# Attention started ahead of the experts, with the second tile's projection in the y bank

### Which function is being tuned?

```python
xn = layernorm(x)                                    # x: 32 x 256 x 128
q, k, v = xn @ Wq.T + bq, xn @ Wk.T + bk, xn @ Wv.T + bv     # 16 heads of 8
q, k = rope(q), rope(k)
attn = softmax(q @ k.T / sqrt(8))
att = (attn @ v) @ Wo.T + bo
# experts: 32 of width 64, each token takes 4 (2 of 4 groups first), all are computed
scores = sigmoid(xn @ router.T)
idx, w = grouped_top4(scores + router_bias); w = 2.5 * w / sum(w)
mixed  = sum over the 4 chosen e of w_e * down_e(silu(gate_e xn) * up_e xn)
shared = shared_down(silu(shared_gate xn) * (shared_up xn))
y = x + att + mixed + shared
```

### Which lines change?

The expert work begins 4 steps ahead of attention and no longer 8. Its pauses, seven spread from step 18 to 66, become six, five of them among steps 1 to 10. The filler products stay in three steps and go in seven. The second tile's four projection columns are made one at a time at steps 2, 3, 5 and 7 into `y_bank`, and are turned in the slots `WB[2:4]`, which hold the routing weights later; those two slots are loaded at step 9. Rounding moves to steps 8 and 10, the selects to 11 to 15 and 20 to 22, the routing of the second tile by 4 steps. On VectorE the maximum of a step now comes behind the gate step. The expert chain has 10 slots instead of 8, and a value head is 9 columns wide instead of 16.

```diff
-VW = 16
+VW = HD + 1
-FIRST = -8
-PAUSES = range(18, 74, 8)
+FIRST = -4
+PAUSES = (1,2,4,6,10,69)
 QM_SLOTS = 6
 FILL = 3
-FILL_STEPS = range(-7, 3)
-PROJECT_STEPS = (-3, -1)
-ROUND_STEPS = (1, 3)
+FILL_STEPS = (-3,-2,-1)
+PROJECT_STEPS = (2,3,5,7)
+ROUND_STEPS = (8,10)
+GATED_FIRST = range(0, 200)
-ROUTE_STEP = 6
+ROUTE_STEP = 10
-CHAIN = 8
-WEIGHT_LAG = 5
+CHAIN = 10
+WEIGHT_LAG = 4
 DOWN_LAG = 6
 Y_STEP = 46
-W_STEPS = (0, 30)
-SELECT_STEP = 4
+W_STEPS = (4,30)
+SELECT_STEPS = (11,12,13,14,15,20,21,22)
+SPREAD_STEP = 9
...
-        late = PT[:, 0:2, :].rearrange("p s (k t) -> p (s k) t", k=2)
-        first_rope = chain[:, 4:8, :]
+        first_rope = chain[:, CHAIN - 4:CHAIN, :]
+        late = WB[:, 2:4, :, :].rearrange("p w k t -> p (w k) t")
...
                 if s == W_STEPS[0]:
-                    for w in range(WIDE_SLOTS):
-                        spread(w)
+                    spread(0)
+                    spread(1)
                     spread_heads(2)
+                if s == SPREAD_STEP:
+                    spread(2)
+                    spread(3)
...
+            def project_late(col):
+                x1, x2 = x_cols(T, 2 * T)
+                w1, w2 = wa_cols(col * D, D)
+                wait(pe, late_done, col)
+                pe.matmul(YB[:, :], w1, x1, start=True, stop=False)
+                pe.matmul(YB[:, :], w2, x1, start=False, stop=False)
+                pe.matmul(YB[:, :], w1, x2, start=False, stop=True).then_inc(proj_done, 1)
...
                 if s in PROJECT_STEPS:
-                    project(1, PROJECT_STEPS.index(s))
+                    project_late(PROJECT_STEPS.index(s))
...
             for s in STEPS:
                 q = half(s)
-                if s % 2 == 0 and 0 <= s // 2 < AP:
+                if s % 2 == 0 and 0 <= s // 2 < AP and s not in GATED_FIRST:
                     maxima(s // 2)
                 if 0 <= s - FIRST < ROUTE_PARTS - 1:
                     route(0, s - FIRST + 1)
-                route_late(s - ROUTE_STEP)
                 if 0 <= q < 2 * MU:
                     (times_up if q % 2 else gated)(q // 2)
+                if s % 2 == 0 and 0 <= s // 2 < AP and s in GATED_FIRST:
+                    maxima(s // 2)
+                route_late(s - ROUTE_STEP)
```

More of the change, by code:

```diff
@@ L154, in turns_at @@
         uses += [("w", i) for i in range(NT) if W_STEPS[i] == s]
-        if 0 <= s - SELECT_STEP < 2 * GROUPS:
-            uses.append(("select", s - SELECT_STEP))
+        uses += [("select", n) for n in range(2 * GROUPS) if SELECT_STEPS[n] == s]
         c, r = divmod(s - PV_STEP - 6, 8)
@@ L398, in spread @@
                     sp.wait_ge(w2_done, 2)
+                    if w >= 2:
+                        sp.wait_ge(qk2_done, 2 * NT)
                 pairs = wide[i, 2 * p:2 * p + 4, :].rearrange("(n e) t -> e n t", e=2)
@@ L486, in project @@
                 pe.wait_ge(x1_done, i + 1)
-                if i:
-                    pe.wait_ge(sel_used, 4)
-                    wait(pe, late_done, 2 * n)
                 for swapped in range(2):
                     w1, w2 = wa_cols((2 * n + swapped) * D, D)
-                    out = SCP[:, swapped * T:(swapped + 1) * T] if i else QKB[2 * n + swapped][:, :]
+                    out = QKB[2 * n + swapped][:, :]
                     pe.matmul(out, w1, x1, start=True, stop=False)
@@ L582, in scores @@
                     pe.wait_ge(m_in[u % 2], 16 * (u // 2 + 1))
-                if a == 0:
-                    pe.wait_ge(late_done, 4)
-                elif a == AP - 3:
+                if a == AP - 3:
                     pe.wait_ge(mx_used, AP)
@@ L588, in scores @@
                 else:
-                    pe.wait_ge(p_done, a - 1 if a > AP - 3 else a)
+                    wait(pe, p_done, a - 1 if a > AP - 3 else a)
                 for kb in range(QB):
@@ L661, in down @@
                     pe.wait_ge(wd_in, 16)
+                    pe.wait_ge(late_done, 4)
                 if e:
@@ L733, in round_qk, with keep_late @@
                 act.activation(qk1[:, n, :], late[:, 2 * n, :] if i else ropesum[n], ACT.Copy).then_inc(qk1_done, 1)
[L735 to L739, removed]
+            def keep_late(col):
+                act.wait_ge(proj_done, 4 + col + 1)
+                act.activation(late[:, col, :], YB[:, :], ACT.Identity, bias=bias[:, col:col + 1]).then_inc(late_done, 1)
             def keep_selected(n, f):
@@ L773, in exponentials @@
                 act.wait_ge(s_done, a + 1)
-                if a == 0:
-                    act.wait_ge(qk2_done, 2 * NT)
                 wait(act, pv_done, a // 2 - 1)
@@ L791, in tanh @@
                     act.wait_ge(xt_done, NT)
-                if 4 <= m < CHAIN:
+                if CHAIN - 4 <= m < CHAIN:
                     act.wait_ge(qk2_done, 2)
@@ L883, in rest_qk, with rope_late @@
                 pool.tensor_tensor(qk2[:, n, :], late[:, 2 * n, :] if i else ropesum[n], raw(qk1[:, n, :]), ALU.subtract).then_inc(qk2_done, 1)
[L885 to L892, removed]
+            def rope_late(n, k):
+                pool.wait_ge(late_done, 2 * n + k + 1)
+                place = late[:, 2 * n + k, :].rearrange("p (b l) -> p b l", b=NB)
+                pool.tensor_tensor(place, place, (cos, sin)[k], ALU.mult).then_inc(turned, 1)
+                if k:
+                    pool.wait_ge(turned, 3 * n + 2)
+                    pool.tensor_tensor(late[:, 2 * n, :], late[:, 2 * n, :], late[:, 2 * n + 1, :], ALU.add).then_inc(turned, 1)
             def route_late(r):
@@ L947, in _ @@
                         pool.wait_ge(routed[1], ROUTING)
-                    rope_late(PROJECT_STEPS.index(s))
+                    rope_late(*divmod(PROJECT_STEPS.index(s), 2))
                 if s in ROUND_STEPS:
```

### Where does the old version spend its time?

One profiled execution on the slowest core, in us unless ns is written; L12 is line 12 of the kernel. 1 busy time (PEld: TensorE's weight loads), 2 busy tenths in 40 slices (PEclk: granted clock), 3 DMA queues, 4 the chain that ended last, 5 costly groups with the idle time before them and its releaser, 6 DMA issues.

```text
span 188.8 us, 3584 instructions; the slowest of 8 cores (185.9 to 188.8 us)
## 1 busy us (share of the span) xinstructions
PE 169.0 (90%) x970; PEld 110.8 (59%) x970; DVE 111.5 (59%) x250; ACT 90.6 (48%) x149; POOL 76.0 (40%) x73
## 2 busy tenths in 40 slices
PE   0089899997999989999999999999999999999963
PEld 0087678884555556665677566567657656755422
DVE  2548997357357656887568475577755756644012
ACT  0384767553245654564354363455435445535421
POOL 8537611897651445429391025222322224322000
PEclk9999999999699999999999999999999999999998
DMA  3896012008949303130100096540039500000001
GB/s 96 206 324 246 6 36 52 0 14 172 247 85 298 82 1 125 36 110 7 41 1 0 18 227 171 122 126 3 9 89 218 120 3 3 1 0 1 3 0 56
DMA packets 9986, 15.83 MB, mean 84 GB/s; under 512 B 1584, under 2 KB 4528, under 8 KB 9840
## 3 DMA queue, kind: packets, MB, share of 16 engines
q1 hardware_dynamic: 8720, 14.59, 29.5%
q10 hardware_dynamic: 1248, 1.02, 2.0%
HBM read 13.31 MB, written 0.66 MB: 74 GB/s over the span
## 4 chain that ended last, share of the span: by engine, by line
PE 82%; DVE 5%; issue 5%; DMA 4%; ACT 2%; ACTq 0%; DVEq 0%
PE y_bank L667 16%; PE max_banks L573 10%; PE misc_bank L606 8%; PE score_banks L591 7%; PE gate_bank L455 5%; PE up_bank L455 4%; DMA tab<-table 4%; PE up_bank L457 4%; PE up_bank L456 4%; PE gate_bank L457 4%; PE gate_bank L456 4%; PE y_bank L451 3%; PE misc_bank L618 2%; PE misc_bank L533 2%; PE misc_bank L451 2%
## 5 line engine op out<-in xcount | busy, mean ns | idle before, releaser
L1102 DVE TENSOR_REDUCE MX<-max_banks 128x4 f32<-128x1024 f32 x32 | 39.2, 1225 | 42.8 <-PE max_banks L573 42.8
L929 POOL TENSOR_TENSOR chain<-chain,WB 128x512 f32<-128x512 f32 x32 | 40.8, 1282 | 54.1 <-DVE chain L1139 40.4
L778 ACT ACTIVATE PT<-score_banks 128x1024 f32<-128x1024 f32 x30 | 30.7, 1022 | 25.5 <-PE score_banks L591 25.5
L667 PE MATMUL y_bank<-chain,wd 128*128 128x512 f32 x68 | 35.7, 611 | 0.0
L794 ACT ACTIVATE chain<-gate_bank 128x512 f32<-128x512 f32 x34 | 20.3, 597 | 29.1 <-PE gate_bank L457 27.7
L1133 DVE SCALAR_TENSOR_TENSOR chain<-chain,gate_bank 128x512 f32<-128x512 f32 x34 | 23.1, 680 | 4.7 <-ACT chain L794 4.7
L1139 DVE SCALAR_TENSOR_TENSOR chain<-chain,up_bank 128x512 f32<-128x512 f32 x34 | 23.2, 682 | 4.3 <-PE up_bank L457 2.9
L573 PEld LDWEIGHTS max_banks<-KS,QM 96*128 96x128 f32 x128 | 17.9, 189 | 8.2 <-issue 7.3
L573 PE MATMUL max_banks<-KS,QM 96*128 96x256 f32 x128 | 22.0, 294 | 0.8 <-ACT NM L766 0.4
L455 PE MATMUL up_bank<-xs,wm 128*128 128x512 f32 x34 | 21.6, 635 | 0.9 <-ACT V L760 0.5
L591 PE MATMUL score_banks<-QM,KS 97*128 97x512 f32 x60 | 19.3, 402 | 0.0
(11 more groups left out here) (177 smaller groups left out, 235.2 us busy)
## 6 DMA issues: line engine op xcount, KB each, us to landing
WB<-wide SPq DMA_DIRECT2D x32, 256.0 KB, 4.8
stage<-moe_w SPq DMA_DIRECT2D x2, 768.0 KB, 10.3
QM<-QS SPq DMA_DIRECT2D x32, 48.0 KB
wd<-moe_w SPq DMA_DIRECT2D x1, 1088.0 KB, 16.7
WB<-moe_w SPq DMA_DIRECT2D x1, 640.0 KB, 11.8
y<-x_all SPq DMA_DIRECT2D x4, 128.0 KB, 1.7
PT<-attn_w SPq DMA_DIRECT2D x1, 336.0 KB, 8.0
x_all<-x SPq DMA_DIRECT2D x1, 256.0 KB, 4.8
```

The source lines that it names most:

```text
L667: pe.matmul(YB[:, :], wd[:, e, :], chain[:, m % CHAIN, :], start=(e == 0), stop=(e == KINDS - 1)).then_inc(d_done, 1)
L778: act.activation(PT[:, a % 4, :], score_bank(a)[:, :], ACT.Exp, scale=1.0 / float(np.sqrt(np.float32(HD)))).then_inc(p_done, 1)
L929: pool.tensor_tensor(chain[:, m % CHAIN, :], chain[:, m % CHAIN, :], WB[:, w % WIDE_SLOTS, r % 2, :], ALU.mult).then_inc(c_done, 1)
L1102: v.tensor_reduce(MX[:, u % 2, 2 * hp:2 * hp + 2, :], MXP[:, :].rearrange("p (h q c) -> p h q c", h=2, q=QB), AX.X, ALU.max, negate=True). ...
```

### How long did it take before?

| | |
|---|---|
| median of 3 runs | 190.95 us (lowest 190.48) |
| profiled execution, its own time | 190.87 us |
| its span (slowest core, core 0) | 188.8 us |
| spans of the 8 cores | 185.9 to 188.8 us |
| mean granted TensorE clock by core | 0.986 to 1.000 |
| busy: PE, DVE, ACT, POOL | 169.0, 111.5, 90.6, 76.0 us |
| chain of work that ended last: PE | 82% of the span |
| the same chain: DVE, issue, DMA, ACT | 5%, 5%, 4%, 2% |

### Faster or slower?

Faster: a run takes 3.3% less time than it did.

The changed kernel takes 185.34 us (lowest 184.20) in place of 190.95 us. The ratio to the kernel before is 0.967, 95% interval 0.960 to 0.974: faster by about 6.3 us. The ratio leaves out one execution of the changed kernel (201.51 us) in which two cores had a clock of 0.85; the two medians alone differ by 5.6 us.

The account below looks back on a forecast made before the run. The prediction took TensorE to bound the kernel. From 190.95 us it subtracted 4.7 for filler and 1.5 for the tail and added 2 for idling and clock: 186.75 us, given as 186.7, range 184.0 to 190.8 us.

Parts of the forecast that it names:

- The rival: Filler steps: filler only lies in waits and the gain is earlier attention; putting filler back costs under 1.5 us; no chance given.
- Filler at 4.7 us: Filler steps: seven of ten groups go, each worth 0.67 us of TensorE's time, if real work takes their place: 4.7 us gained.
- Tail at 1.5 us: End of attention: down products 31 to 33 move behind the last product with V, about 1 us returns: 1.5 us gained.
- 2 us for idling and clock at the start of attention: Attention steps 0 to 10: TensorE idles 4 to 5 us; net of earlier idling and clock loss, 2 us is charged.
- Moving gates between steps "saves nothing in itself": Between steps: with TensorE as the bound, moving gates, projections and selects saves nothing in itself.
- Ten slots at a few tenths: Expert chain: ten slots save a few tenths of a microsecond.
- narrower value heads at nothing: Product with V: narrower value heads stream the same 256 columns and save nothing.
- The way to the other side: Steps 8 and 10: GpSimd's late rope delays ScalarE; TensorE idles 4 us more, lower clock costs 3: 194 us; slower 0.05.

### Why was the prediction right, and which steps missed?

The prediction was 186.7 us with a range of 184.0 to 190.8 us; 185.34 us was measured. The direction is right, the gain was 6.3 us and not 4.2 us, and three of the steps were off. That the time lies inside the range is in part luck: the gains of filler and tail were taken 2.6 us too large, while a charge of 2 us that wasn't due and a gain that wasn't foreseen made up for about 4.6 us the other way.

**The main cause** is that TensorE, which bounds the kernel, has less work ahead of the last product with V: seven filler groups are gone and three down products lie behind it. With these two parts alone put into the kernel before, the stretch from the first gate product to the last product with V fell from 159.9 to 154.5 us; the whole change brought 152.7 us. So 5.4 of 7.2 us come from them. In time the two parts together brought 3.4 us by the ratio (interval 1.8 to 5.0 us), as on six of the eight cores of that kernel's profile the clock also fell. The rival, that filler only lay in waits and the earlier attention was the gain, fails: the filler put back into the changed kernel lengthened the stretch by 3.6 us.

**Filler at 4.7 us: mechanism right, size too large.** Seven of the ten filler groups were counted as 4.7 us. Without them the kernel before took 187.54 against 190.63 us, and its stretch was 2.7 us shorter: the groups had taken 4.35 us of TensorE, and 1.4 us of waits opened in their place (among them the wait for the gate's VectorE step, 2.0 us in place of 1.1, and a wait of 0.5 us for the up's, where there was none). Put back into the changed kernel, the same filler costs 3.6 us in the stretch. I had counted nearly all of its time as gain.

**Tail at 1.5 us: mechanism right, too large by the trace.** Three down products were to move behind the last product with V. With three pauses at the end and nothing else, the last product with V in the kernel before came 2.5 us earlier and the end grew from 7.2 to 8.85 us: 0.9 us net. In time it was 0.8% (interval 0.35 to 1.3%, so 0.7 to 2.5 us), which doesn't tell 0.9 from 1.5 us. I had taken 1 us as the price of the longer end; it is 1.6 to 1.7 us. The prediction also reads four down products directly ahead of the last product with V. That row holds four matmuls, and a down product is two of them (68 for 34 units), so it was two down products; the sum doesn't use this.

**2 us for idling and clock at the start of attention: the wrong step.** The prediction had TensorE idle 4 to 5 us in attention's steps 0 to 10 and then lose clock. The idling came, the clock loss didn't. TensorE idled 3.5 to 3.7 us in these steps, which took 14.5 to 14.7 us; before it was 1.7 us in 22 us. But over the whole stretch idle time only rose from 4.3 to 4.7 us up to 5.8 to 6.3 us, and with filler and tail alone changed in the kernel before it already stood at 5.8 to 6.0 us. So that rise belongs to the filler and is in its 2.7 us; the early start of attention moved waits about and added some 0.2 us. And from 20 to 50 us the granted clock was 1.00 on all eight cores of the changed kernel's profile, where two of eight before had 0.95 and 0.94, one of them the slowest core. What that cost is the difference between their time from the first gate product to the first scores, 39.0 us, and that of the others, 37.3 to 37.7 us: 1.4 us. The same shows across the profiles: between 20 and 50 us the clock fell on 12 of 40 cores of the five kernels in which attention starts late, and on one of 40 cores of the five in which it starts early. So the term wasn't a loss of 2 us but a small gain. An estimate of it for the slowest core: the 7.2 us of the stretch less 1.7 us for the longer end leave 5.5 us of the measured 6.3 us, and the other 0.8 us would be this clock. The Trainium skill, page "TensorE: Matmul & The Clock Gate", section "Part 1: The HAM clock gate (the "warmup" mystery)", gives two levels, 2.4 GHz and half of it. The trace agrees: with the early pauses moved to later steps, a window of 4 us in which TensorE did nothing shows a granted clock of 0.50.

**Moving gates between steps "saves nothing in itself": failed.** With one pause moved from step 10 to step 70, so that gates fall on even attention steps and not on odd ones, the changed kernel was 7 us slower by the ratios, and its stretch grew from 152.7 us to between 157.3 and 157.7 us on the six cores that kept their clock. Eight steps took 16.44 us and not 15.76. The trace names one part: on even steps the down product no longer covers Exp, ScalarE reads the turned maximum 0.74 us after its product started in place of 0.37 us, and the next maximum product waits for it. The kernel before flipped this parity at each of its seven pauses, the changed one keeps the good one from step 11 to 68. I hold it for most of the 1.8 us that filler and tail leave open, and a count from the traces points the same way. Idle time is the same with and without the rest of the change (5.8 to 6.0 us with filler and tail alone, 5.8 to 6.3 us with all of it), so the 1.8 us lie in rows in which TensorE shows as busy. From each start to the next, shown waits left out, the gate, up, down, maximum and score products of the stretch took 113.3 us with filler and tail alone, 110.6 us in the changed kernel, and 113.7 us again when its gates were put on even steps; the second tile's projection took 0.4 us more in its new place. The trial in the other kernel didn't show it, though: moving the pauses of the kernel before, filler and tail changed, so that gates stay on odd steps made the stretch 1.4 us longer and not shorter, as pairs of pauses bared the reduction of a maximum (2.5 us of waits against 0.8). How the 1.8 us divide is therefore open, but for the slots.

**Ten slots at a few tenths and narrower value heads at nothing: right.** With eight slots the changed kernel's stretch is 0.3 us longer. The product with V takes 380 ns with 9 columns and 382 ns with 16.

**The way to the other side** (GpSimd's rope holds up ScalarE, 194 us) didn't come in the changed kernel. A stall of another kind lies close to it: with the early pauses moved to later steps the kernel took 200.08 us. The rounding of the second tile left the borrowed slots at 56.2 us and not at 47.6 us, SyncE issued the last expert weights only behind them, and ScalarE waited 9.1 us for these.

### What carries over to other kernels?

Filler on the bounding engine has a price by its time less the waits that it covers: here 2.7 of 4.35 us in the kernel before, and 3.6 of 4.45 us in the changed one. So take it out alone and look at what opens. Where two streams of work are laid step by step into each other, look at which product stands between the scores and the next use of the bank that Exp's engine must read: the parity of a schedule was worth 4.9 us here, more than seven filler groups. Buffers that are borrowed from a later stage put every transfer behind them in the same issue queue at risk.

### What did the runs show of the hardware?

- The granted clock didn't follow the total of TensorE's idle time. From 32 to 36 us and from 44 to 48 us of the changed kernel TensorE was idle for 1.34 and 1.37 us and kept 1.00; the slowest core before was idle for 1.06 and 0.54 us in two windows in a row and then had 0.69, though none of its waits there was longer than 0.79 us. In the same kernel six of the eight cores kept 1.00 from 20 to 50 us with like waits. Two kernels with three filler groups and late attention, alike up to step 68, had the fall on one and on six of eight cores. Each of these falls cost 1.4 us.
- A busy row of PE can hide a wait of 0.23 us: the rows of the slower order (gates on even steps) show no idle before the maximum, and only the start times against ScalarE's row give it away.
